# Both halves of the image in the same column order: one blur product for 128 channels, edge columns exchanged both ways, chunks in the order 0, 3, 1, 2

### What does this kernel compute?

```python
def _L0_conv_ref(input, kernel):          # depthwise 4x4 blur, each channel by itself
    x = jnp.pad(input, ((0, 0), (0, 0), (3, 3), (3, 3)), mode='wrap')
    ...
def _L1_conv_ref(x, w1, b1, w2, b2):
    KERNELS = (1, 3, 5, 7, 9, 11, 13)
    gap = jnp.mean(x, axis=(2, 3))
    hmid = jax.nn.relu(jnp.einsum('bc,ec->be', gap, w1) + b1)
    s = jax.nn.relu(jnp.einsum('be,ce->bc', hmid, w2) + b2)
    q_s = jnp.clip(jnp.floor(s), 0, n_k - 2); q_b = q_s + 1
    pools = stack([_maxpool_same(x, k) for k in KERNELS])
    return (s - q_s) * pools[q_b] + (q_b - s) * pools[q_s] + x
x = x + _L0_conv_ref(_gn(x), L0_conv_kernel)     # x is (2, 256, 128, 128), 32 groups
x = x + _L1_conv_ref(_gn(x), L1_conv_w1, L1_conv_b1, L1_conv_w2, L1_conv_b2)
```

### What was edited?

- Both halves lie in image order. The same taps then hold for both, so that one product with 128 weight columns replaces two with 64, and the blur matrices shrink to half. Each half now has a real neighbour column on one side and the image's edge on the other: 66 columns are loaded and blurred instead of 65.
- For each radius one column is copied to the right edge of the left half and one to the left edge of the right half; the first needs chunk 0, the second the last chunk. The edge places are filled with a very small number on GpSimd and VectorE.
- Radius 2 runs through its chunks in the order 1, 3, 0, 2, radius 3 to 6 in the order 0, 3, 1, 2. Round (6, 0) no longer runs between (5, 2) and (5, 3).
- The image is loaded in four cuts, the last of them behind the first blur tile's data. One pair product moves from behind tile 5 to behind tile 6, and of the two behind tile 7 one goes behind the last tile.
- Two of the four last stores are issued by ScalarE's queue, and the start of a final sum waits for each block's ScalarE read by itself.

```diff
-BLUR_COLS = HALF + 1
+BLUR_COLS = PLACES
 BN = 4 * H
 BN_CHUNKS = HALF * H // BN
-XT_CUTS = [0, 17, 33, 49, 57, 65]
+XT_CUTS = [0, 17, 33, 53, 66]
...
-ORDER = ([(1, c) for c in range(CHUNKS1)] + [(r, c) for r in (2, 3, 4) for c in range(ROUNDS)]
-         + [(5, 0), (5, 1), (5, 2), (6, 0), (5, 3), (6, 1), (6, 2), (6, 3)])
+SEQUENCE = (0, 3, 1, 2)
+FIRST_SEQUENCE = (1, 3, 0, 2)
+ORDER = ([(1, c) for c in range(CHUNKS1)] + [(2, c) for c in FIRST_SEQUENCE]
+         + [(r, c) for r in (3, 4, 5, 6) for c in SEQUENCE])
...
-WOVEN = {2: 1, 3: 1, 4: 1, 5: 2, 6: 1, 7: 2, 8: 1}
+WOVEN = {2: 1, 3: 1, 4: 1, 5: 1, 6: 2, 7: 1, 8: 1}
...
-LOADS = ["xc0", "xc1", "xc2", "sample", "consts", "xc3", "region0", "xc4", "region1", "xc5", "region2", "xc6", "region3",
+LOADS = ["xc0", "xt3", "xc1", "xc2", "sample", "consts", "xc3", "region0", "xc4", "region1", "xc5", "region2", "xc6", "region3",
...
-            load("xt3")
-            load("xt4")
...
-                buf = pools[radius]
+                buf, last = pools[radius], (CHUNKS1 if radius == 1 else ROUNDS) - 1
                 sp.wait_ge(pool_chunk, pool_count(radius, 0))
-                for half in range(2):
-                    mine, other = slice(half * OWN, (half + 1) * OWN), slice((1 - half) * OWN, (2 - half) * OWN)
-                    sp.dma_start(buf[mine, 0], buf[other, 1]).then_inc(neighbour_in, 16)
+                if radius == 4:
+
+                    sp.wait_ge(pairs_done, OTHERS)
+                sp.dma_start(buf[0:OWN, PLACES - 1], buf[OWN:P, 1]).then_inc(right_in, 16)
+                sp.wait_ge(pool_chunk, pool_count(radius, last))
+                sp.dma_start(buf[OWN:P, 0], buf[0:OWN, HALF]).then_inc(left_in, 16)
 
             for k in range(ROUNDS - 1):
                 sp.wait_ge(sum_out, BLOCKS * (k + 1))
-                sp.dma_start(out[k], round_cols(own, k).rearrange("p w h -> p (w h)")).then_inc(stored, 16)
-            for i in range(BLOCKS):
-
-                if i % 2:
-                    sp.wait_ge(last_out, i // 2 + 1)
-                else:
-                    sp.wait_ge(sum_out, BLOCKS * (ROUNDS - 1) + i // 2 + 1)
-                sp.dma_start(out[ROUNDS - 1][:, i * 512:(i + 1) * 512], round_bank(ROUNDS - 1, i)).then_inc(stored, 16)
+                sp.dma_start(out[SEQUENCE[k]], round_cols(own, SEQUENCE[k]).rearrange("p w h -> p (w h)")).then_inc(stored, 16)
+
+            sp.wait_ge(sum_out, BLOCKS * (ROUNDS - 1) + 1)
+            sp.dma_start(out[SEQUENCE[-1]][:, 0:512], round_bank(SEQUENCE[-1], 0)).then_inc(stored, 16)
+            sp.wait_ge(last_out, 1)
+            sp.dma_start(out[SEQUENCE[-1]][:, 512:1024], round_bank(SEQUENCE[-1], 1)).then_inc(stored, 16)
...
+            pool.wait_ge(weights_ready, 1)
+            pool.wait_ge(conv_done, BANKS)
+            after(nc.gpsimd.memset(pool2[0:OWN, 0], NEG))
+            after(nc.gpsimd.memset(pool2[OWN:P, PLACES - 1], NEG))
+            nc.gpsimd.memset(pool3[0:OWN, 0], NEG).then_inc(edges, 1)
+            pool.wait_ge(edges, 1)
+            pool.wait_ge(pairs_done, OTHERS)
+            after(nc.gpsimd.memset(pool4[0:OWN, 0], NEG))
+            nc.gpsimd.memset(pool4[OWN:P, PLACES - 1], NEG).then_inc(edges, 1)
...
-                        for half in range(2):
-                            mine = slice(half * OWN, (half + 1) * OWN)
-                            mats = blur_mat[0:rows, half * MAT_COLS:(half + 1) * MAT_COLS].rearrange("p (o q) -> p o q", q=OROWS)
-                            mat = mats[:, TCOL:TCOL + LAG, 0:b - a] if ahead else mats[:, 0:outs, 0:b - a]
-                            mm = nc.tensor.matmul(dst[mine, first:outs, a - top:b - top], blur_in[0:rows, t + ahead, r, mine], mat,
-                                                  start=(ahead == 0), stop=(ahead == 1 or last))
+                        mat = mats[0:rows, TCOL:TCOL + LAG, 0:b - a] if ahead else mats[0:rows, 0:outs, 0:b - a]
+                        mm = nc.tensor.matmul(dst[:, first:outs, a - top:b - top], blur_in[0:rows, t + ahead, r], mat,
+                                              start=(ahead == 0), stop=(ahead == 1 or last))
                     if r == ROW_TILES - 1 or (r == HALF_TILES - 1 and not last):
                         mm.then_inc(conv_done, 1)
...
             def begin_sum(k):
                 if k < 2:
                     pe.wait_ge(base_out, BLOCKS * (k + 3))
-                else:
-                    pe.wait_ge(sum_out, BLOCKS * (k - 1))
                 for i in range(BLOCKS):
+                    if k >= 2:
+                        pe.wait_ge(sum_out, BLOCKS * (k - 2) + i + 1)
                     for j in range(BLOCKS):
                         kept = slice(j * QUAD, (j + 1) * QUAD)
-                        mm = nc.tensor.matmul(sum_ps[k % 2][i][quadrant(i, j, True)], four[kept, 0:QUAD], round_bank(k, i)[kept],
+                        mm = nc.tensor.matmul(sum_ps[k % 2][i][quadrant(i, j, True)], four[kept, 0:QUAD], round_bank(SEQUENCE[k], i)[kept],
                                               start=True, stop=False)
...
+            for i in (2, 3):
+                if i == 2:
+                    act.wait_ge(sum_out, BLOCKS * (ROUNDS - 1) + 2)
+                else:
+                    act.wait_ge(last_out, 2)
+                act.dma_start(out[SEQUENCE[-1]][:, i * 512:(i + 1) * 512], round_bank(SEQUENCE[-1], i)).then_inc(stored, 16)
...
-                    mine, mixed = own[:, HALF:HALF + 1], conv_ps[n % CONV_RING][:, 0:H].rearrange("p (w h) -> p w h", w=1)
+                    mine, mixed = own[:, PLACES - LAST_OUTS:], conv_ps[n % CONV_RING][:, 0:LAST_OUTS * H].rearrange("p (w h) -> p w h", w=LAST_OUTS)
...
-                    dve.wait_ge(neighbour_in, 32 * (radius - 1))
+                    dve.wait_ge(left_in, 16 * (radius - 1))
+                if c == ROUNDS - 1:
+                    dve.wait_ge(right_in, 16 * (radius - 1))
+                if radius > 2:
+                    dve.wait_ge(edges, 1 if radius < 5 else 2)
...
-                    dve.wait_ge(base_done, BLOCKS * (c + 1))
+                    dve.wait_ge(base_done, BLOCKS * (SEQUENCE.index(c) + 1))
...
+                    dve.wait_ge(blurred, 2)
+                    stepped(nc.vector.memset(own[0:OWN, 0], NEG))
...
-    half_cols = np.stack([HALF - np.arange(BLUR_COLS), HALF - 1 + np.arange(BLUR_COLS)])
+    half_cols = (np.arange(2)[:, None] * HALF + np.arange(PLACES)[None, :] - 1) % W
...
-    blur_cols = np.stack([HALF + 1 - tile_cols, HALF - 1 - BACK + tile_cols]) % W
+    blur_cols = (np.arange(2)[:, None] * HALF + tile_cols[None, :] - 1 - BACK) % W
```

More of the change, by code:

```diff
@@ L51 @@
 AHEAD = TCOL - LAG
+LAST_OUTS = BLUR_COLS - (TILE_COLS - 1) * TCOL
 MAT_COLS = (TCOL + LAG) * OROWS
@@ L99 @@
 SHIFT_AFTER = 1
-WOVEN = {2: 1, 3: 1, 4: 1, 5: 2, 6: 1, 7: 2, 8: 1}
+WOVEN = {2: 1, 3: 1, 4: 1, 5: 1, 6: 2, 7: 1, 8: 1}
 SQUARED = {g: 2 for g in range(4, 12)}
 SQUARES_SUMMED = 13
-OWN_SUM_AFTER = (2, 2)
+OWN_SUM_AFTER = (2, 0)
 OWN_STD_AT = 17
-OWN_HID_AFTER = (3, 2)
-SCORE_AFTER = (3, 3)
-LOADS = ["xc0", "xc1", "xc2", "sample", "consts", "xc3", "region0", "xc4", "region1", "xc5", "region2", "xc6", "region3",
+OWN_HID_AFTER = (3, 1)
+SCORE_AFTER = (3, 2)
+LOADS = ["xc0", "xt3", "xc1", "xc2", "sample", "consts", "xc3", "region0", "xc4", "region1", "xc5", "region2", "xc6", "region3",
          "xc7", "xc8", "region4", "region5"]
@@ L206, in build @@
         blur_in = low[:, 0:OWN_C].rearrange("p (t r m) -> p t r m", r=ROW_TILES, m=P)
-        LOW_HALVES = OWN_C
+        LOW_REGIONS = OWN_C
+        LOW_HALVES = LOW_REGIONS + 2 * TR * TC
         LOW_SETUP = LOW_HALVES + 2 * M_COLS * H
-        LOW_REGIONS = 2 * POOL - H - 2 * TR * TC
         halves = [low[:, LOW_HALVES + i * M_COLS * H:][:, 0:M_COLS * H] for i in range(2)]
@@ L220, in build @@
         setup_tmp = low[:, at:at + 3 * NEAR].rearrange("p (w n) -> p w n", w=3)
-        assert at + 3 * NEAR <= LOW_REGIONS
+        assert at + 3 * NEAR <= 2 * POOL - H
         high = sb("high", [P, POOL])
@@ L234, in build @@
         pairs = sb("pairs", [P, NEAR_BLOCKS, OTHERS, NB])
-        blur_mat = sb("blur_mat", [P, 2 * MAT_COLS])
+        blur_mat = sb("blur_mat", [P, MAT_COLS])
         w1_gap = sb("w1_gap", [P, HID, OTHERS])
@@ L283, in build @@
         pool_chunk = sem("pool_chunk")
-        neighbour_in = sem("neighbour_in")
+        left_in, right_in, edges = sem("left_in"), sem("right_in"), sem("edges")
         sample_in, sampled, shift_mm, shifted = sem("sample_in"), sem("sampled"), sem("shift_mm"), sem("shifted")
@@ L368, in _ @@
             nc.gpsimd.memset(ones_region[:], 1.0 / REGIONS).then_inc(fills, 1)
-            for buf in (own, pool1, pool3):
-                ins = nc.gpsimd.memset(buf[:, PLACES - 1], NEG)
             for a in along:
@@ L373, in _ @@
                 ins = nc.gpsimd.memset(a[:, :, H + 1:H + 2], NEG)
-            ins.then_inc(fills, 1)
+            after(ins)
+            after(nc.gpsimd.memset(pool1[0:OWN, 0], NEG))
```

(58 more changed lines are left out.)

### What did one profiled run look like?

How to read it: one execution, slowest core, us unless ns; L and a number is a source line. 1 busy time by engine, 2 the same in 40 slices (tenths; PEclk the granted TensorE clock), 3 DMA queues, 4 the chain that set the end, 5 groups by cost and what they waited for, 6 DMA issues and landing times. The chain is left out here.

```text
span 195.8 us, 5704 instructions; the slowest of 8 cores (193.1 to 195.8 us)
## 1 busy us (share of the span) xinstructions
PE 139.4 (71%) x2556; PEld 116.2 (59%) x2556; DVE 155.9 (80%) x165; ACT 67.9 (35%) x142; POOL 30.1 (15%) x82
## 2 busy tenths in 40 slices
PE   0000399968789999988999999701599998574930
PEld 0000399967789789987999999501268874311210
DVE  0369219999997823999999999799999999999420
ACT  3000003232068509999877300010005342314070
POOL 3006778998000000000000000000000000000000
PEclk9999999999999999999999995555579999967596
DMA  5999999999957606887994000000000000050428
GB/s 164 268 293 324 330 318 345 318 329 284 363 196 184 212 32 184 246 263 212 322 291 179 13 3 0 0 13 0 0 3 3 17 7 2 5 218 20 197 120 308
DMA packets 7961, 32.25 MB, mean 165 GB/s; under 512 B 960, under 2 KB 1984, under 8 KB 7168
## 3 DMA queue, kind: packets, MB, share of 16 engines
q1 hardware_dynamic: 5344, 19.62, 30.6%
q10 hardware_dynamic: 2592, 12.26, 20.1%
HBM read 27.35 MB, written 4.19 MB: 161 GB/s over the span
## 5 line engine op out<-in xcount | busy, mean ns | idle before, releaser
L451 PE MATMUL pair_ps<-high 128*64 128x154 f32 x512 | 36.5, 296 | 2.8 <-issue 2.5
L451 PEld LDWEIGHTS pair_ps<-high 128*64 128x64 f32 x512 | 34.4, 134 | 3.4 <-issue 3.1
L437 PE MATMUL conv_ps<-blur_mat,low 128*64 128x104 f32 (+6 forms) x680 | 32.0, 249 | 3.4 <-issue 1.7
L437 PEld LDWEIGHTS conv_ps<-blur_mat,low 128*64 128x64 f32 (+1 forms) x680 | 29.8, 146 | 5.6 <-issue 3.8
L766 DVE TENSOR_TENSOR along<-low 128x2048 f32<-128x2048 f32 x12 | 27.5, 2289 | 0.7
L789 DVE TENSOR_TENSOR low<-along 128x2048 f32<-128x2048 f32 x12 | 27.4, 2284 | 0.0
L606 ACT ACTIVATE high<-high,neg_shift 128x1024 f32<-128x1024 f32 x16 | 19.0, 1186 | 13.8 <-DMA high<-in_groups_x 13.6
L708 DVE SCALAR_TENSOR_TENSOR own<-conv_ps,own_r,own 128x512 f32<-128x512 f32 (+1 forms) x17 | 11.8, 719 | 14.6 <-PE conv_ps L437 14.6
L451 PE MATMUL pair_ps<-low,high 128*64 128x154 f32 x256 | 18.5, 297 | 1.2 <-ACT pairs L611 1.2
L451 PEld LDWEIGHTS pair_ps<-low,high 128*64 128x64 f32 x256 | 17.0, 135 | 1.8 <-ACT high L606 1.7
L684 DVE BATCH_NORM_STATS2 bn<-own 128x6 f32<-128x512 f32 x16 | 10.0, 682 | 8.9 <-DMA own<-in_own_t 8.7
(11 more groups left out here) (180 smaller groups left out, 252.5 us busy)
## 6 DMA issues: line engine op xcount, KB each, us to landing
high<-in_groups_x ACTq DMA_DIRECT2D x12, 665.0 KB, 5.3
low<-in_own_c SPq DMA_DIRECT2D x8, 640.0 KB, 20.2
low<-in_groups_x ACTq DMA_DIRECT2D x6, 665.0 KB, 6.2
out<-own SPq DMA_DIRECT2D x3, 1024.0 KB, 4.1
high<-in_groups_x SPq DMA_DIRECT2D x4, 665.0 KB, 26.0
own<-in_own_t SPq DMA_DIRECT2D x2, 1024.0 KB, 11.5
low<-in_groups_x SPq DMA_DIRECT2D x2, 665.0 KB, 21.6
own<-in_own_t SPq DMA_DIRECT2D x1, 1088.0 KB, 7.3
```

What stands on the lines that cost most here:

```text
L437: mm = nc.tensor.matmul(dst[mine, first:outs, a - top:b - top], blur_in[0:rows, t + ahead, r, mine], mat, start=(ahead == 0), stop=(ahead ...
L451: mm = nc.tensor.matmul(dst[mine], packed[g % PACKS][:, n * PATCH:(n + 1) * PATCH], region[g % TILES][:, r:r + NR, c:c + NC], start=(turn ...
```

### How fast was the old version?

| | value |
|---|---|
| time, median of 3 runs | 198.17 us (198.11 to 198.4) |
| profiled execution, its own time | 197.72 us |
| span of its slowest core (the others 193.1 to 195.6) | 195.8 us |
| VectorE busy | 155.9 us (80%) |
| TensorE products busy | 139.4 us (71%) |
| ScalarE busy | 67.9 us (35%) |
| GpSimd busy | 30.1 us (15%) |
| mean granted TensorE clock of that core | 0.896 of full |
| blur products (L437), recorded instructions | 680 |
| pair products (L451), recorded instructions | 768 |

### What happened to the run time?

New time over old: 1.1296, so slower.

The changed kernel takes 224.21 us (median of 4 runs, 223.22 to 225.3) against 198.25 us before: a ratio of 1.1296, 95% interval 1.1249 to 1.1344, 13% slower. The forecast was 193.7 us. In the two profiled executions the spans of all cores moved alike, from 193.1 to 195.8 us to 218.9 to 221.4 us.

What follows compares the result with a forecast made beforehand. TensorE and VectorE in turn were taken to bound the kernel. The score coming 4 us earlier and 0.5 us less wait for the last sums made -4.5 us, giving 193.7 us, range 189.8 to 198.0 us.

Steps and rivals of the forecast that it cites:

- The price of the narrow product: Blur on TensorE: one half-wide instruction takes 6.33/106 = 60 ns, so two take 120 ns.
- The price of the wide product: Blur on TensorE: a full-wide instruction takes 103 ns, at least 87 ns; 340 of them save about 5.8 us.
- The way to the other side: Blur on TensorE: unhidden loading of 128 weight columns, 147 ns a product, 202.5 us in all; chance of slower 0.12.
- The copy to the left edge: Radius 2, before the columns of (3, 0): copy issued only after chunk (2, 0), about 2 us of added wait.
- The late image cut: Start of the kernel: loading the last image cut later may cost 0.5 us.
- VectorE's lead: Before the score: most of 7.0 us of waits for late blur banks goes, less 2 us, leaving 5 us.
- The moved pair product: TensorE before the score: 32 instructions of 78 ns moved behind the last tile bring that tile 2.5 us forward.
- The tail: End of the kernel, where VectorE waits 4.09 us for the last sums: may lose 0.5 us by finer waits.

### Why was the prediction wrong?

**The cause.** Blurring all 128 channels with one product instead of two products of 64 channels made the kernel 13% slower. It costs TensorE time in two ways. First, TensorE's clock did not come up under the wide products: it stayed at the 1.2 GHz level from 26 to 56 us, until pair products had run, although TensorE was busy without a break, and a tile took 8.7 us. With narrow products in the first two tiles alone, the wide third tile took 4.63 us, and the spans fell by 14 us. Second, at full clock a wide product is slower than two narrow ones side by side: 4.66 us a tile against 3.10 us, worth 5 us more in the span. With narrow products throughout, the changed kernel took 204.2 us instead of 224.2 us. The old kernel with wide products alone took 232.8 us beside 207.5 us, 12% more; on cores of equal clock (0.87 and more) it spanned 218.4 to 222.8 us against 193.9 to 197.2 us. With narrow products, the copy to the left edge issued first and the last image cut loaded early, the rest of the change was level with the old kernel (median spans of 194.8 and 195.5 us), so nothing beyond these three parts is needed to explain the loss.

**The price of the narrow product** was the step that turned the sign. The prediction took 60 ns for a narrow instruction, 120 ns for two, from a stretch of the trace from 22 to 30 us. The pace doubled in the middle of that stretch, at 28.3 us: the loads of 64 columns take 228 ns before and 138 ns after it, while the granted clock reads 1.00 all along. At full pace 80 instructions take 3.10 us, 39 ns each and 78 ns for two. So the price was an average over two paces and fits neither.

**The price of the wide product** was set at 103 ns, between 87 ns, read from products with 15 streamed columns, and 120 ns. It is 4.66/40 = 116 ns at full clock and 17.26/80 = 216 ns at the lower level. Instead of saving 17 ns on each of 340 instructions (5.8 us), it costs 116 - 78 = 38 ns (13 us of TensorE) at full clock. As far as the records show, the narrow ones win because the halves work beside each other. The Trainium skill, TensorEngine Tiling (Array Packing), section Tiling Modes, says that different tiles of the array can load weights and multiply in parallel; the trace agrees, since two narrow instructions of 137 ns of load each come every 78 ns, while a wide one, with 192 ns of load, comes every 116 ns.

**The clock** had no term at all. The prediction priced every instruction as if a busy TensorE had one pace. The trace of the old kernel already showed otherwise, 2 us after the one microsecond from which the 87 ns were read. Core 1: the stretch and its length, busy time and count of TensorE and of the other engines, then granted clock, DMA share and GB/s:

```profile
116.00:117.00 1.00, 1.00 (x12) 1.00 (x11) 1.00 (x1) 0.00 (x0) 0.00 (x0) 1.00 0.00 0
117.00:118.00 1.00, 1.00 (x10) 1.00 (x9) 0.97 (x6) 0.00 (x0) 0.00 (x0) 0.75 0.00 0
118.00:119.00 1.00, 1.00 (x7) 1.00 (x6) 1.00 (x5) 0.00 (x0) 0.00 (x0) 0.50 0.00 0
```

TensorE ran products with 120 weight columns there, one behind the other since 114.2 us; it stayed busy all the time, and the clock fell from 1.00 to 0.50, with 7 instructions in a microsecond instead of 12. The Trainium skill, TensorE: Matmul & The Clock Gate, Part 1, says that sustained matmul activity releases the throttle. That does not hold as it stands here: 26 us of wide float32 products without a pause did not release it, and it was released under pair products, which run two narrow ones side by side.

**The way to the other side** was named as weight loading that does not hide behind the streaming, at 147 ns against 120 ns and 202.5 us. The direction was right and so was the place, but both prices were wrong (116 against 78 ns), and the larger part, the clock, was missing. It also let only half of TensorE's extra work reach the end. The blur products occupy 20.1 us more (52.1 against 32.0 us), the last blur bank came 19.0 us later, and the end 25.6 us later.

**The copy to the left edge** was found rightly: the copy for radius 2 is issued only after chunk (2, 0), and the next operation needs it. It was put at 2 us from a median of 1.9 us for the small copies, most of which run when no loads do. While this one runs, the region loads fill the DMA engines (busy share 0.9 and more in most slices of 116 to 127 us), and the two copies of that radius landed after a median of 5.5 us; the wait was 5.99 us. Putting it first saved only 1.6 us of span and 2.7 us of time in the changed kernel, since TensorE was late for the score as well. That this is near the forecast 2 us is luck: the wait was three times as long.

**The late image cut** was put at 0.5 us. The statistics were complete 3.9 us later (23.76 against 19.82 us) and the first blur product started 2.1 us later, since before it had waited 1.67 us for the blur tile's data anyway.

**VectorE's lead.** The 7.0 us of waits for late banks were to vanish. In the changed kernel VectorE waits 32.4 us for blur banks instead of 14.6 us. With narrow products put back the last bank did come 1.8 us earlier than before, so this step would have gone the right way without the wide product. The moved pair product was priced a little high, at 78 ns an instruction; a group of 32 instructions takes 2.35 us, 73 ns each, as the average had longer products in it.

**The tail** was to lose 0.5 us by finer waits. From the end of VectorE's last pool quarter to the end it takes 13.6 us (207.8 to 221.4) against 12.3 us (183.5 to 195.8), with a wait of 4.81 us instead of 4.09 us. It was not tried by itself.

### What carries over to other kernels?

Do not merge two half-wide float32 products for the sake of fewer instructions alone: here each merged pair cost 38 ns more at full clock. Compare the time of a whole tile at full clock, not that of an instruction. Before averaging a stretch of TensorE, look whether its instructions have one duration or two; here the granted clock read 1.00 through a stretch at half pace, and only the durations told. What runs ahead of the wide products matters too: narrow products in the first two tiles were worth 14 us.

### What did the runs show of the hardware?

- TensorE can be busy without a pause for 26 us at the lower clock level. In the old kernel with wide products the clock also fell, from 1.00 to 0.50 by its record, between 87 and 88 us, in the midst of wide products that alternated 128 and 64 contraction rows, and was back at 1.00 at 95 us, under pair products. Why the clock stays low under wide products was not tried.
- Alternating products of 128 and of 64 contraction rows cost 2.6 us in one tile. In the kernel before, tile 7, whose second products have 64 rows, takes 5.69 us, while tile 3 takes 3.10 us. With the 66 columns of the change the same products have 80 rows, and with narrow products that tile took 3.11 us. The two timelines:

```profile
65.36 5.69 PE L437 MATMUL conv_ps<-blur_mat,low 128*64 128x104 f32 x78
```

```profile
68.44 3.11 PE L450 MATMUL conv_ps<-blur_mat,low 128*64 128x104 f32 x78
```

  The Trainium skill, TensorEngine Tiling (Array Packing), section Tiling Modes, says that changing the tiling mode drains the engine; the trace fits that, with about 2.6 us for one tile. It is a gain of the change.
- The time to load weights goes with the columns: 137 ns for 64 and 192 ns for 128 columns at full clock, and 189 ns for the median of tile 7 in the wide-product version of the old kernel, half of whose loads have 64 rows instead of 128. The Trainium skill, TensorE: Matmul & The Clock Gate, LDWEIGHTS, says that the time goes with the columns and not with the rows, and the trace agrees in that. For 128 columns its rule gives an estimate of 107 ns, where the trace has 192 ns.
